# Two fewer counted groups, shared banks for the edge sums, and one more wait in every pair of comparisons

## The diff under test

Two groups move from counted to gathered (156 and 52), and the last but one block of counts shrinks from 22 to 20 groups. There are 16 dummy matmuls instead of 11 ahead of the loop, and one in each of the first 5 counted groups instead of the first 20. The edge sums of two consecutive groups lie in one PSUM bank, and VectorE adds windows two at a time, after the second of the pair. VectorE's wait for its first key comparison of a pair of groups, so far in the first 7 pairs, stands in all. Loads of x, scalings, splits, list stages and the tests on the input move to other steps (the tests to step 92), and three DMAs change place in their queues.

```diff
@@ -23,8 +23,8 @@
 WIN_A = 12
 FROM_B = 5
 WIN_B = 15
-GROUPS_C = 158
-BLOCKS_C = (12, 12, 17, 25, 30, 30, 22, 10)
+GROUPS_C = 156
+BLOCKS_C = (12, 12, 17, 25, 30, 30, 20, 10)
 CHUNK = 2
 CHUNKS = 4
 SLOTS = 7
@@ -45,17 +45,18 @@
 PAD = 8192
 PARTS = 3
 SLOTS_W = (2, 6, 10, 14, 18)
-SUMMED = (0, 2, 4, 5)
-SPLITS_W = (10, 16, 26)
-RESTS_W = (7, 13, 19, 23)
-ROWS_W = (1, 4, 7, 10, 13, 16, 19)
-COLUMNS_W = (1, 22, 25, 28, 31, 34)
-SCALES_W = (5, 30, 33, 36, 39, 43)
+SUMMED = (0, 1, 2, 3)
+SPLITS_W = (18, 21, 25)
+RESTS_W = (5, 8, 11, 14)
+ROWS_W = (0, 3, 6, 9, 12, 15, 18)
+COLUMNS_W = (3, 22, 26, 50, 56, 62)
+SCALES_W = (7, 31, 35, 58, 64, 70)
 STAGES_G = (16, 48, 96)
-STAGES_W = (5, 14, 20)
-W_LISTS = 2
-W_IDENT = 5
-PORT = 14
+STAGES_W = (5, 17, 23)
+W_LISTS = 3
+W_IDENT = 3
+W_TESTS = 92
+PORT = 200
 BATCHES_G = 2
 KEEP = 0
 KEEP_FROM = 0
@@ -63,14 +64,14 @@
 SUM = 670
 COUNT = 750
 KEPT = 0
-HITS = 2280
+HITS = 2350
 HITS_W = 16
 GAP = 6
 GATHER_FIRST = 15000
 ACT_FROM = 5
 TEST_STEP = 3
-FILL_HEAD = 11
-FILLS = ((20, 1),)
+FILL_HEAD = 16
+FILLS = ((5, 1),)
 LOAD_0 = 4
 
 
@@ -277,6 +278,11 @@
         warm = sb("warm", [1, 1])
 
         ps = ctx.enter_context(nc.psum_tensor("ps", [P, 8, BANK], F32))
+
+        def sum_of(w):
+
+            at = w % 2 * BANK // 2
+            return ps[:, SUMS + w // 2 % BANKS_S, at:at + WIN]
 
         first_lists_loaded = sem("first_lists_loaded")
         lists_loaded = sem("lists_loaded")
...
+        def light(w):
+
+            return w in G_OF or C_OF[w] % BATCH == BATCH - 1
+
+        ADD_AT = [next(w for w in range(READY[f] + 1, G) if light(w)) for f in range(1, F - 1)] + [G + 1]
...
@@ -463,9 +474,9 @@
             slot(0)
             sp.dma_start(firsts[:, :], starts.unsqueeze(0)).then_inc(firsts_loaded, 16)
             columns_piece(T_ORDER[0])
+            chunk(1)
             sp.dma_start(dst_l[:, FIRST * ROWS:T], dst[:, FIRST * ROWS:T]).then_inc(lists_loaded, 16)
             sp.dma_start(starts_l[:, FIRST:G], starts_p[:, FIRST:G]).then_inc(lists_loaded, 16)
-            chunk(1)
             slot(1)
             for w in range(G):
                 if w in X_AT:
@@ -579,9 +590,9 @@
             act.dma_start(srci[:, :], src[:, GC * ROWS:T]).then_inc(sources_loaded, 16)
             act.dma_start(eps_1[:, 0:1], eps.unsqueeze(0).to_broadcast([P, 1]),
                           allow_slow_non_contiguous=True).then_inc(eps_loaded, 16)
-            act.dma_start(src_l[:, FIRST * ROWS:], src[:, FIRST * ROWS:GC * ROWS]).then_inc(lists_loaded, 16)
             act.wait_ge(bounds_made, 2)
             nc.scalar.activation(warm[0:1, 0:1], epsc[0:1, 0:1], ACT.Sqrt).then_inc(table_warmed, 1)
+            act.dma_start(src_l[:, FIRST * ROWS:], src[:, FIRST * ROWS:GC * ROWS]).then_inc(lists_loaded, 16)
             act.wait_ge(eps_loaded, 16)
             nc.scalar.activation(eps_1[:, 1:2], eps_1[:, 0:1], ACT.Copy, bias=1.0).then_inc(eps_made, 1)
 
@@ -749,8 +760,9 @@
             def edge_sum(w, j, rows_v, hits_v):
 
                 c0, n = (0, WIN_A) if j == 0 else (FROM_B, WIN_B)
-                last = nc.tensor.matmul(ps[:, SUMS + w % BANKS_S, c0:c0 + n], rows_v[:, j * D:(j + 1) * D], hits_v[:, 0:n],
-                                        start=(j == 0), stop=(j == ROWS - 1), skip_group_check=True)
+                last = nc.tensor.matmul(sum_of(w)[:, c0:c0 + n], rows_v[:, j * D:(j + 1) * D], hits_v[:, 0:n],
+                                        start=(w % 2 == 0 and j == 0), stop=(j == ROWS - 1),
+                                        skip_group_check=True)
                 if j == ROWS - 1:
                     last.then_inc(window_summed, 1)
 
@@ -784,8 +796,8 @@
                 f, u0, u1 = units(w)
                 ua = u0 + (u1 - u0 + 1) // 2
                 multiply(f, u0, ua)
-                if w >= BANKS_S:
-                    pe.wait_ge(window_added, w - BANKS_S + 1)
+                if w % 2 == 0 and w >= 2 * BANKS_S:
+                    pe.wait_ge(window_added, w - 2 * BANKS_S + 2)
                 if w in G_OF:
                     n = G_OF[w]
                     k = n % SLOTS
@@ -1030,6 +1042,8 @@
             def hits_k(m):
 
                 r = m % RING_K
+                if m == RING_K - 2:
+                    dve.wait_ge(window_summed, 1)
                 if m >= RING_K:
                     dve.wait_ge(counts_made, m - RING_K + 3)
 
@@ -1101,8 +1115,7 @@
             dve.wait_ge(bands_made, 2)
             clamp(0, 2 * LOADS, 0)
             for w in range(G + LAG):
-                if w >= LAG:
-                    v = w - LAG
+                for v in (w - LAG - 1, w - LAG) if w > LAG and (w - LAG) % 2 == 1 else ():
                     if v in C_OF:
                         g = C_OF[v]
                         n = g - load_from(g)
@@ -1124,11 +1137,12 @@
                     b0, b1 = columns_of(g)
                     if v < 4 * NB or b0 != b1:
                         dve.wait_ge(x_scaled, max(T_ORDER.index(b) for b in range(b0, b1 + 1)) + 1)
-                    dve.wait_ge(window_summed, v + 1)
+                    if v % 2 == 0:
+                        dve.wait_ge(window_summed, v + 2)
                     if v > 0:
                         dve.wait_ge(window_added, v)
                     to = aggT[:, bass.ds(first, WIN)]
-                    nc.vector.tensor_tensor(to, to, ps[:, SUMS + v % BANKS_S, 0:WIN], ALU.add).then_inc(window_added, 1)
+                    nc.vector.tensor_tensor(to, to, sum_of(v), ALU.add).then_inc(window_added, 1)
                 if w in C_OF:
                     m = C_OF[w]
                     if m % 2 == 0 and m + AHEAD < GC:
@@ -1191,10 +1205,10 @@
                                             ALU.is_gt).then_inc(wide_made, 1)
                     dve.wait_ge(wide_made, 1)
                     nc.vector.memset(tick[:, 0:1], 0.0).then_inc(path_known, 1)
-                if w - 1 in READY[1:F]:
-                    add_block(READY.index(w - 1) - 1, w - LAG + 1)
-                    dve.wait_ge(block_added, READY.index(w - 1))
-                    if READY.index(w - 1) == F - 1:
+                if w in ADD_AT:
+                    add_block(ADD_AT.index(w), (w - LAG + 1) // 2 * 2)
+                    if w == ADD_AT[F - 2]:
+                        dve.wait_ge(block_added, F - 1)
                         nc.vector.memset(tick[:, 1:2], 0.0).then_inc(sums_complete, EARLY)
 
             def hidden_stats(stored):
```

More of the change, by code:

```diff
@@ L403, in store_of @@
             return next(m for m in range(GC) if C_AT[m] >= w)
-        assert len(SPLIT_AT) == len(SPLIT_B) and len(REST_AT) == len(SUM_B) and len(T_AT) == len(SCALE_AT) == len(X_AT) - 1 == NB - 1
+        assert len(SPLIT_AT) == len(SPLIT_B) and len(REST_AT) == len(SUM_B) and G % 2 == 0 and LAG == 2 and len(T_AT) == len(SCALE_AT) == len(X_AT) - 1 == NB - 1
         STAGES = list(STAGES_G) + [GC]
@@ L420, in load_to @@
             return LOAD_0 if g < LOAD_0 else min(g - g % LOADS + LOADS, GC)
-        CLAMP_G = min(GC - GC % LOADS + 3 * LOADS, G)
+        CLAMP_G = min(GC - GC % LOADS + 3 * LOADS, G - LOADS)
         W_CLAMP = 2
@@ L425, in gnn_layer @@
         assert G_AT[0] > 1 and W_CLAMP < G_AT[0] + LAG and W_CLAMPS < min(C_AT[2 * LOADS], G_AT[CLAMP_G - GC])
-        W_TESTS = READY[0] + 8
+        def light(w):
+            return w in G_OF or C_OF[w] % BATCH == BATCH - 1
+        ADD_AT = [next(w for w in range(READY[f] + 1, G) if light(w)) for f in range(1, F - 1)] + [G + 1]
         W_LAST = W_TESTS - 2
@@ L429, in gnn_layer @@
         assert W_LISTS + 1 < G_AT[0] and W_LISTS < STAGES_W[0]
-        TEST_F = next(f for f in range(1, F) if READY[f] + 5 > W_TESTS + 8 * TEST_STEP)
-        W_WORST = READY[TEST_F] + 5
+        TEST_F = next(f for f in range(1, F) if READY[f] + 8 > W_TESTS + 8 * TEST_STEP)
+        W_WORST = READY[TEST_F] + 8
         W_SHARED = W_WORST + 4
         assert W_TESTS + 8 * TEST_STEP < W_WORST and W_SHARED + 2 < READY[TEST_F + 1]
-        assert sum(w in C_OF for w in range(W_SHARED)) < CORNER
+        assert W_TESTS + 8 * TEST_STEP + LAG < C_AT[CORNER]
         @block.sync
```

## The program it belongs to

```python
msg = node_feat[src] + edge_feat
neigh = jax.ops.segment_sum(msg, dst, num_segments=node_feat.shape[0])
rst = (1.0 + eps[0]) * node_feat + neigh
h = rst @ W1 + b1
mean = jnp.mean(h, axis=0)
var = jnp.var(h, axis=0)
h = (h - mean) * jax.lax.rsqrt(var + BN_EPS) * gamma + beta
h = jax.nn.relu(h)
out = h @ W2 + b2
...
x = _layernorm(x + out, axis=-1)
```

## Baseline

| what | value |
|---|---|
| time of the profiled execution, its span | 258.5 us, 256.6 us |
| TensorE matmul busy | 241.4 us (94%) |
| VectorE busy | 183.0 us (71%) |
| ScalarE busy | 131.3 us (51%) |
| GpSimd busy | 173.9 us (68%) |
| granted TensorE clock, mean | 0.994 |
| one counted group's three count matmuls, mean each | 187, 296 and 348 ns |
| 75 matmuls of the block of 22 groups (332 columns), mean each | 304 ns |
| 20 dummy matmuls inside the loop | 7.9 us busy in all |
| TensorE idle before L752, released by VectorE's window add | 3.3 us |

### Its profile

How to read it: one execution, slowest core, us unless ns; L and a number is a source line. 1 busy time by engine, 2 the same in 40 slices (tenths; PEclk the granted TensorE clock), 3 DMA queues, 4 the chain that set the end, 5 groups by cost and what they waited for, 6 DMA issues and landing times.

```text
span 256.6 us, 6704 instructions
## 1 busy us (share of the span) xinstructions
PE 241.4 (94%) x2094; PEld 198.3 (77%) x2098; DVE 183.0 (71%) x704; ACT 131.3 (51%) x231; POOL 173.9 (68%) x114
## 2 busy tenths in 40 slices
PE   5999989998998999999989999999999999999980
PEld 2777767977897998888868888888888889744970
DVE  3985887986987887888868758775757411278873
ACT  2443645764555555565545545445443330276794
POOL 4685288888888888888888888888888850460000
PEclk9999999999999999999999999999999999999997
DMA  3987988999886898897887888787886420000033
GB/s 92 283 195 180 267 218 186 233 233 192 201 180 160 197 206 181 178 213 183 189 187 161 175 194 187 170 181 161 162 183 130 81 32 3 0 0 3 3 125 130
DMA packets 38621, 40.00 MB, mean 156 GB/s; under 512 B 5762, under 2 KB 26296, under 8 KB 38584
## 3 DMA queue, kind: packets, MB, share of 16 engines
q1 hardware_dynamic: 23608, 32.76, 44.8%
q0 software_dynamic: 14400, 6.56, 21.3%
q10 hardware_dynamic: 576, 0.21, 0.4%
HBM read 37.92 MB, written 1.60 MB: 154 GB/s over the span
## 4 chain that ended last, share of the span: by engine, by line
PE 77%; DVE 13%; issue 4%; DVEq 2%; ACT 2%; DMA 1%; SPq 0%
PE ps L743 27%; PE ps L752 19%; PE ps L779 10%; PE ps L773 7%; PE ps L722 4%; PE ps L851 4%; DVE hit_k L1050 3%; DVE hit_l L1054 2%; PE ps L837 2%; PE ps L770 2%; DVE aggT L1131 2%; PE ps L703 1%; DMA big<-in_dst_firsts_dram 1%; ACT big L671 1%; DVE hit_k L1044 1%
## 5 line engine op out<-in xcount | busy, mean ns | idle before, releaser
L545 POOL DMA_INDIRECT egat<-in_x_dram,srci x100 | 164.3, 1643 | 42.0 <-issue 28.0
L631 ACT ACTIVATE big<-ps 128x500 f32 x158 | 96.4, 610 | 94.5 <-PE ps L779 92.6
L752 PEld LDWEIGHTS ps<-hit_c,ebuf 128*128 128x128 f32 x632 | 104.1, 196 | 14.2 <-DVE aggT L1131 5.3
L752 PE MATMUL ps<-hit_c,ebuf 128*128 128x12 f32 (+1 forms) x632 | 96.4, 227 | 4.9 <-DVE aggT L1131 3.3
L1131 DVE TENSOR_TENSOR aggT<-aggT,ps 128x20 f32 x208 | 35.8, 172 | 51.3 <-PE ps L752 39.4
L743 PE MATMUL ps<-big,xN 128*128 128x452 f16 (+6 forms) x200 | 58.2, 292 | 0.6 <-issue 0.4
L743 PE MATMUL ps<-big,x_room 128*128 128x452 f16 (+6 forms) x200 | 58.3, 292 | 0.1
L743 PE MATMUL ps<-big,xr 128*128 128x452 f16 (+6 forms) x200 | 58.3, 292 | 0.0
L779 PE MATMUL ps<-hit_k,hit_l 128*128 128x375 f16 x158 | 55.0, 348 | 0.0
L773 PE MATMUL ps<-hit_k,hit_l 128*128 128x300 f16 x158 | 46.8, 296 | 0.0
L1050 DVE TENSOR_TENSOR hit_k<-iota_b,key 128x752 f16<-128x752 f16 x79 | 43.0, 544 | 0.2
(11 more groups left out here) (97 smaller groups left out, 192.8 us busy)
## 6 DMA issues: line engine op xcount, KB each, us to landing
ebuf<-in_edge_lists_dram SPq DMA_DIRECT2D x79, 256.0 KB
egat<-in_edge_lists_dram SPq DMA_DIRECT2D x50, 128.0 KB, 3.2
egat<-in_x_dram,srci POOLq DMA_INDIRECT x100, 4.6
aggT<-in_x_columns_dram SPq DMA_DIRECT2D x6, 256.0 KB, 3.7
xN<-in_x_rows_dram SPq DMA_DIRECT2D x6, 256.0 KB, 3.6
out_dram<-big SPq DMA_DIRECT2D x5, 256.0 KB
w_sb<-in_L_gnn_W_dram SPq DMA_DIRECT2D x2, 128.0 KB
out_dram<-big SPq DMA_DIRECT2D x2, 128.0 KB
```

Source lines behind the costliest of these rows:

```text
L545: return nc.gpsimd.indirect_dma_start(to, None, x[:, :], bass.IndirectOffsetOnAxis(ap=ix, axis=0), compute_op=op)
L631: nc.scalar.activation(cnt[:, :, bass.ds(lows[m - load_from(m)], WIN)], ps[:, m % BANKS_C, 0:KEYS].rearrange("p (t n) -> p t n", n=WIN), A ...
L752: last = nc.tensor.matmul(ps[:, SUMS + w % BANKS_S, c0:c0 + n], rows_v[:, j * D:(j + 1) * D], hits_v[:, 0:n], start=(j == 0), stop=(j == R ...
```

## On the chip

The kernel now needs 6.6% more time.

The changed kernel takes 276.92 us, the kernel before, in the same series, 260.51 us (medians of ten runs each). The ratio is 1.066, with a 95% interval of 1.060 to 1.071: slower by 6.6%. The profiled execution took 276.24 us, with a span of 274.4 us and a mean granted TensorE clock of 0.899 (before: 0.994). Ratios leave out runs that lie well above a kernel's others; where an experiment's runs spread, they are told with it. One of the changed kernel's ten runs took 417.13 us, at a mean granted clock of 1.00; what happened in it is not known.

The account below looks back on a forecast made before the run. GpSimd was taken to bound the loop: its last gather would begin 3 to 7 us earlier than 208 us. So 257.5 minus 5 us, tail unchanged, gave 252.3 us, range 247.5 to 256.0.

Parts of the forecast that it names:

- almost without a gap: Loop of groups: TensorE runs with hardly any gap, and it and GpSimd's back-to-back gathers from 30 us pace the loop.
- should bring the short ones forward: Head: longer unbroken dummy run brings 0.34 us matmuls before 24.5 us; with fifteen dummies leaving the loop, 6.5 us taken.
- Pairwise adds perhaps 1 of 3.3 us of waits: Loop: adding windows two at a time saves TensorE perhaps 1 us of its 3.3 us of waits.
- GpSimd, not TensorE, decides: Loop's end: TensorE alone would end some 10 us earlier, but GpSimd's last gather begins only 3 to 7 us before 208.
- the saving on slots: Head, GpSimd: an earlier loop loads slots earlier, so most of the slot-load wait goes, about 5 to 6.5 us.
- the wait after each first comparison: VectorE in each pair: a gap in its work may bring gathers nearer 1.54 us, up to 0.07 us each, some 7 us.
- mostly where it has slack: VectorE: the extra waits cost about 0.1 us in each of 71 pairs, mostly where VectorE has time to spare.
- Fewer counts and the narrower block: TensorE in the loop: two counts of 0.83 us fewer save 1.7 us, the block with 75 narrower matmuls about 0.9.
- The tail stays as it is: After the loop: the tail was expected not to change.
- The way to the other side: Head stays broken, slot loads late, gathers at 1.94 us; four more gathers push the loop's end 7.8 us, to 265 us.

## Review

### Why the prediction was wrong

The forecast was a gain of 5 us (252.3 us, 247.5 to 256.0); the changed kernel is 6.6% slower.

- **The main cause was not among its terms.** The prediction had TensorE run "almost without a gap" and put the moved list stages and splits at nothing; that step failed. VectorE got the last list stage in step 23 (20 before), among the splits of x in steps 18, 21 and 25. It made the window adds late, TensorE stood idle for 1.86 us at 43.7 us, its granted clock fell from 2.4 to 1.2 GHz, and it stayed there from 44.9 to 89.2 us although TensorE was busy from 45.6 us on without a gap. In that stretch 32 groups took 43.8 us instead of 31.5. With only that list stage moved to step 40 the longest pause there was 0.84 us, the clock stayed up, and the profiled time was 261.13 instead of 276.24 us; the ratio to the kernel before was 1.0084 (1.0046 to 1.0123). With the pause filled by twelve dummy matmuls it was 260.46 us, with the adds just as late. So of the 18.1 us by which the loop ended later, 15.4 us are this pause and what it did to the clock (232.90 against 217.53 us with the list stage moved). The Trainium skill (TensorE: Matmul & The Clock Gate, HAM oscillation — how this bites in real kernels) tells of a kernel whose matmuls wait for DMA between bursts and start each burst again at the lower clock; the fall after the pause here is of that kind, though this wait, 1.86 us, is for an engine and shorter than the waits told of there.

- **The length of the stretch, not the pause, is the price.** Twenty-four dummy matmuls in a row, 6 us into the stretch, brought the clock back at 56.1 us with the pause left as it was, and the time fell to 264.64 us. Why the loop's own mix of matmuls kept the lower clock for 44 us, where in one traced run of the kernel before with a pause put in it took 6.8 us to recover, is open. Open, too, is what made four of ten runs with the pause filled, and one of ten with the stage moved, take over 275 us: their mean granted clocks (0.865 to 0.905, against 0.957 to 0.989 in the others) say only that they spent longer at the lower clock. One of 26 runs of the kernel before beside the experiments did so as well (287.8 us at 0.778).

- **That a longer unbroken run of dummy matmuls at the start "should bring the short ones forward": not shown; 6.5 us for it: wrong.** They came at 7.3 instead of 24.5 us. But the kernel before had them at 7.0 us in another execution, the one with a pause put into step 26, whose head is unchanged: the 24.5 us belonged to one execution and not to that head. And after 22 groups the changed loop stood 0.62 us behind the kernel before. TensorE waited: 1.36 us for the identity on VectorE, 2.5 us in three waits for ScalarE's stores of x's parts, and the clock fell again for 3.4 us at 14.2 and at 24.4 us. Dummy matmuls were removed and the sums of x's parts moved to earlier steps; no run tells what each of the two did.

- **"Pairwise adds perhaps 1 of 3.3 us of waits", as a saving: about right for the pairs, undone by the extra waits.** In the changed kernel TensorE's waits for window adds rose from 3.3 to 6.6 us (nine waits). But with VectorE's extra waits taken back and the pairwise adds kept they were 3.2 us, of which 1.5 us are the pause. From 46 us to the end of the loop they were 2.7 us before, 1.7 us with the extra waits taken back, and 4.1 us with both.

- **"GpSimd, not TensorE, decides": wrong.** The last gather was to begin 3 to 7 us before 208 us: four more gathers add 7.8 us, less waiting for slots takes off 5 to 6.5 us, shorter gathers some 7 us. It began at 219.3 us. No wait of TensorE for a gather shows in the changed kernel, and GpSimd waited more for slots (25.6 instead of 14.0 us). With the pause repaired these waits were still 15.2 to 16.0 us: the saving on slots was to come from an earlier head, and the head was not earlier. So the last gather began at 210.8 us (pause filled) and 212.0 us (list stage moved), and in the latter TensorE waited 0.9 us once for a gather: GpSimd comes close to the end of the loop, no more.

- **That the wait after each first comparison makes gathers shorter: right, at 0.04 instead of up to 0.07 us each.** The mean gather took 1643 ns before, 1592 ns with the waits in all pairs and 1629 ns with them in the first seven. The Trainium skill (SBUF — State Buffer, SBUF: two separate sides) says that VectorE in its two-port modes and GpSimd shut each other out of a shared port pair for a whole instruction; shorter gathers where VectorE waits between its comparisons agree with that, and no run shows it directly. **That these waits cost VectorE time "mostly where it has slack": wrong.** Taking the waits back gave 273.25 instead of 276.24 us in two traced executions with the same half-clock stretch, so they cost 3 us there. No run takes them back with the pause repaired; whether they are also the 2.8 us by which the loop then still ends late is not shown.

- **The tests moved to step 92 were not priced either.** The changed kernel loses 5.7 us between the 88th and the 120th group. With the pause filled and the tests put back to their early steps that loss went, but the 48th group was done 5.8 us later: their cost moved with them.

- **Fewer counts and the narrower block, 2.6 us: right for the block, not separated for the counts.** The block's 75 matmuls took 291 instead of 304 ns each, 1.0 us in all where 0.9 us was forecast. From the 120th to the last group the changed kernel gains 3.6 us, in a stretch where neither tests nor lists stand; what the two counts give of it no run shows alone.

- **"The tail stays as it is": right.** From the end of the last window add to the end of the span it took 41.5 us, before 41.8 us.

- **The way to the other side was the wrong one.** It had slower gathers push the end to 265 us; VectorE's lateness and the clock did it.

### What to carry to other kernels

Where one engine runs without a gap, ask of a change what new gap it can get, above all where several pieces of a helper's rare work come together in neighbouring steps: a gap of 1.86 us here cost 15 us by way of the clock. Read the granted clock over the whole span, and the duration of one matmul shape along it, before pricing single instructions. Work taken from the engine in front gained nothing in the head here, where that engine then waited for its helpers. A pause that threatens is cheaply met by moving the helper's work some steps away (nine of ten runs kept the clock here) or by filler just in front of it (six of ten).

### What the runs showed of the hardware that was not expected

- In the kernel before, a 375-column matmul took 0.49 us until 24.5 us although the granted clock of those windows reads 1.00; the first clock record lies at 24.7 us. The changed kernel's first record lies at 7.3 us, and its matmuls are short from there until the clock falls at 14.2 us. Ahead of the first record the duration of a matmul tells the clock, not the column of the profile.
- A TensorE that was busy without a gap from 45.6 us on stayed at 1.2 GHz until 89.2 us; in the same place twenty-four dummy matmuls in a row, begun at 52.2 us, brought it back at 56.1 us.
- The same head of one kernel had short matmuls from 24.6 us in one execution, and at 7.0 us, with a fall from 8.9 to 15.7 us, in another.
- Useless work made the kernel faster twice, by the traced executions: 2.07 us of it by 15.8 us (276.24 to 260.46), 5.90 us of it by 11.6 us.
